# Cross attention of layer 1: the keys of all heads in ten pieces of 128 rows in place of eleven of 112

## The diff under test

`WN` = 10 pieces of P = 128 rows take the place of `VN` = 11 of `VR` = 112 in cross attention 1. The last piece has 80 rows, since 1232 = 9 x 128 + 80. The folded values are made in 20 units in place of 22, each of two pieces of the same batch; the value blocks `VX` that they are cut from get margins of 128 zeros. A tile has ten transposes and ten value products, and ScalarE's copy takes 128 partitions x 1280 columns in place of 112 x 1408. Cross attention 0 keeps its eleven pieces.

```diff
+WN = -(-SC // P)
...
-        FIRST, PROJ, PIECES = 1, 3, 11
-        PAD = VR
+        FIRST, PAD = 1, P
...
-            self.VW = sb(ctx, self.L + "VW", [VR, VN, B, D])
+            self.VW = sb(ctx, self.L + "VW", [P, WN, B, D])
...
-            self.units = [[(t // VN, t % VN) for t in (2 * u, 2 * u + 1)] for u in range(VN * B // 2)]
+            self.blocks = [sorted({P * i // self.wdt, min(P * i + P - 1, SC - 1) // self.wdt}) for i in range(WN)]
+
+            self.units = [[(t // WN, t % WN) for t in (2 * u, 2 * u + 1)] for u in range(WN * B // 2)]
...
-            self.VX = sb(ctx, L + "VX", [P, 3, 384])
+            self.VX = sb(ctx, L + "VX", [P, 3, P + self.wdt + P])
...
-                        at = self.PAD + VR * i - self.wdt * e
-                        last = T.matmul(bank(7)[0:VR, x * D:(x + 1) * D], self.VX[:, (8 * b + e) % 3, at:at + VR], self.wo[:, e, :],
+                        at = self.PAD + P * i - self.wdt * e
+                        last = T.matmul(bank(7)[:, x * D:(x + 1) * D], self.VX[:, (8 * b + e) % 3, at:at + P], self.wo[:, e, :],
...
-                (b, i), (b1, i1) = self.units[n]
-                if b == b1:
-                    last = C.copy(self.VW[:, i:i + 2, b, :], bank(7)[0:VR, :].rearrange("p (a d) -> p a d", a=2))
-                else:
-                    C.copy(self.VW[:, i, b, :], bank(7)[0:VR, 0:D])
-                    last = C.copy(self.VW[:, i1, b1, :], bank(7)[0:VR, D:2 * D])
+                b, i = self.units[n][0]
+                last = C.copy(self.VW[:, i:i + 2, b, :], bank(7).rearrange("p (a d) -> p a d", a=2))
...
-        pT = ring(ctx, "l_pT", 2, [VR, VN * P])
+        pT = ring(ctx, "l_pT", 2, [P, WN * P])
...
-                    for i in range(VN):
-                        last = T.matmul(bank(7)[:, 0:D], pT[o % 2][:, i * P:(i + 1) * P], x.VW[:, i, o % B, :],
-                                        start=i == 0, stop=i == VN - 1)
+                    for i in range(WN):
+                        n = min(P, SC - i * P)
+                        last = T.matmul(bank(7)[:, 0:D], pT[o % 2][0:n, i * P:(i + 1) * P], x.VW[0:n, i, o % B, :],
+                                        start=i == 0, stop=i == WN - 1)
...
-                    for i in range(VN):
-                        last = T.transpose(PS[0:VR, 4 * BANK + i * P:4 * BANK + (i + 1) * P], s[p % 3][:, i * VR:(i + 1) * VR], ident[:, :])
+                    for i in range(WN):
+                        n = min(P, SC - i * P)
+                        last = T.transpose(PS[0:n, 4 * BANK + i * P:4 * BANK + (i + 1) * P], s[p % 3][:, i * P:i * P + n], ident[:, :])
...
-                    C.copy(pT[p % 2][:, :], PS[0:VR, 4 * BANK:4 * BANK + VN * P]).then_inc(d_pT, 1)
+                    C.copy(pT[p % 2][:, :], PS[:, 4 * BANK:4 * BANK + WN * P]).then_inc(d_pT, 1)
```

More of the change, by code:

```diff
@@ L831, in __init__ @@
             self.M = M
-            self.VW = sb(ctx, self.L + "VW", [VR, VN, B, D])
+            self.VW = sb(ctx, self.L + "VW", [P, WN, B, D])
             self.ctxT, self.hm = sb(ctx, self.L + "ctxT", [P, 2, B * NCTX]), sb(ctx, self.L + "hm", [P, 2])
             self.cw = ((0, P), (1, DC - P))
-            self.blocks = [sorted({112 * i // self.wdt, (112 * i + 111) // self.wdt}) for i in range(VN)]
-            self.units = [[(t // VN, t % VN) for t in (2 * u, 2 * u + 1)] for u in range(VN * B // 2)]
+            self.blocks = [sorted({P * i // self.wdt, min(P * i + P - 1, SC - 1) // self.wdt}) for i in range(WN)]
+            self.units = [[(t // WN, t % WN) for t in (2 * u, 2 * u + 1)] for u in range(WN * B // 2)]
             self.need = [sorted({8 * b + j for b, i in unit for j in self.blocks[i]}) for unit in self.units]
@@ L844, in host @@
             self.w, self.vT = sb(ctx, L + "w", [P, 2 * self.inner]), sb(ctx, L + "vT", [P, self.nblk, B * NCTX])
-            self.VX = sb(ctx, L + "VX", [P, 3, 384])
-            self.ctx_s = self.VX[0:NCTX, 0:2, :].rearrange("p a n -> p (a n)").rearrange("p (b c) -> p b c", b=B)
+            self.VX = sb(ctx, L + "VX", [P, 3, P + self.wdt + P])
+            self.ctx_s = self.VX[0:NCTX, :, :].rearrange("p a n -> p (a n)")[:, 0:B * DC].rearrange("p (b c) -> p b c", b=B)
             self.wv, self.wo = self.w[:, :].rearrange("p (k n) -> p k n", k=2), self.w[:, :].rearrange("p (k n) -> p k n", k=8)
```

## What the kernel has to compute

```python
def _L1_xattn_ref(x, context, Wq, Wk, Wv, Wo, bo):      # HEADS 16, DIM_HEAD 64
    q = (x @ Wq).reshape(B, Nq, h, dh)
    k = (context @ Wk).reshape(B, Nk, h, dh)
    v = (context @ Wv).reshape(B, Nk, h, dh)
    scores = jnp.einsum('bqhd,bkhd->bhqk', q, k) * scale
    attn = jax.nn.softmax(scores, axis=-1)
    out = jnp.einsum('bhqk,bkhd->bqhd', attn, v).reshape(B, Nq, h * dh)
    return out @ Wo + bo
...
x = _layernorm(x + _L1_attn_ref(x, ...))                # a tanh recurrence over the 1024 tokens
x = _layernorm(x + _L1_xattn_ref(x, ctx_768, ...))
```

## Where the time went without the edit

| | before |
|---|---|
| time, median of 3 runs | 2274.22 us (2273.91 to 2276.14) |
| the profiled execution | 2272.53 us, span 2270.8 us |
| TensorE busy | 1748.2 us (77%) |
| VectorE busy | 1741.7 us (77%) |
| ScalarE busy | 1378.5 us (61%) |
| GpSimd busy | 885.8 us (39%) |
| mean granted TensorE clock | 0.845 |

### One profiled run, no edit

One profiled execution on the slowest core, in us unless ns is written; L12 is line 12 of the kernel. 1 busy time (PEld: TensorE's weight loads), 2 busy tenths in 40 slices (PEclk: granted clock), 3 DMA queues, 4 the chain that ended last, 5 costly groups with the idle time before them and its releaser, 6 DMA issues. The chain is left out here.

```text
span 2270.8 us, 36318 instructions
## 1 busy us (share of the span) xinstructions
PE 1748.2 (77%) x12094; PEld 1085.5 (48%) x12104; DVE 1741.7 (77%) x4446; ACT 1378.5 (61%) x3475; POOL 885.8 (39%) x983
## 2 busy tenths in 40 slices
PE   8939999999976777776566666658399999956664
PEld 4512333333335566665445444445177767733333
DVE  4668888888716888885888888874378878769997
ACT  1204666666742343343148888889999996246665
POOL 2420000000006767763333333310186586534443
PEclk9957999999977999997677777776699999966666
DMA  2001111111011000000000000001000000000000
GB/s 81 19 21 30 30 28 29 28 30 30 17 46 31 13 31 13 13 8 1 19 1 19 1 1 1 1 1 35 24 1 19 1 1 1 1 35 17 17 17 21
DMA packets 42807, 41.54 MB, mean 18 GB/s; under 512 B 16054, under 2 KB 34670, under 8 KB 42622
## 3 DMA queue, kind: packets, MB, share of 16 engines
q1 hardware_dynamic: 42622, 39.23, 6.5%
HBM read 22.03 MB, written 4.19 MB: 12 GB/s over the span
## 5 line engine op out<-in xcount | busy, mean ns | idle before, releaser
L763 ACT ACTIVATE ST<-ST,aexp 128x1 f32<-128x1 f32 x2046 | 581.6, 383 | 2.3 <-PEq L57 2.3
L597 ACT ACTIVATE PT<-PS 128x512 f32<-128x512 f32 x576 | 309.8, 597 | 219.3 <-PE PS L482 188.0
L558 DVE CUSTOM_DVE_ANT_0 junk<-PS,maskw 128x128 bf16<-128x128 f32 (+3 forms) x512 | 226.4, 486 | 33.8 <-PE PS L459 33.8
L459 PE MATMUL PS<-KT,QT 48*128 48x512 bf16 (+3 forms) x768 | 190.2, 351 | 54.1 <-DMA QT<-QS 33.0
L561 DVE TENSOR_REDUCE MX<-PS 128x1 f32<-128x512 f32 x256 | 164.5, 684 | 27.7 <-PE PS L459 24.8
L501 PE MATMUL PS<-PT,VP 128*32 128x256 f32 (+1 forms) x2560 | 184.2, 370 | 0.0
L631 POOL TENSOR_SCALAR nm<-MX 128x16 f32<-128x16 f32 x32 | 6.5, 203 | 430.9 <-DVE MX L564 430.9
L94 PE MATMUL PS<-ident,X 128*128 128x128 f32 x256 | 62.8, 334 | 143.9 <-DVE X L128 129.0
L1663 PE MATMUL PS<-L_xattn_VW,l_pT 112*128 112x256 f32 x704 | 157.4, 379 | 2.9 <-issue 2.9
L459 PEld LDWEIGHTS PS<-KT,QT 48*128 48x128 bf16 x768 | 58.4, 94 | 199.9 <-issue 80.3
L1648 PE MATMUL PS<-Q,l_xT 128*128 128x512 f32 (+1 forms) x384 | 144.0, 525 | 1.7 <-DVE l_s L1696 1.7
(11 more groups left out here) (322 smaller groups left out, 4516.7 us busy)
## 6 DMA issues: line engine op xcount, KB each, us to landing
KT<-KS SPq DMA_DIRECT2D x192, 32.0 KB, 2.0
QT<-QS SPq DMA_DIRECT2D x192, 32.0 KB, 2.0
xs<-in_x SPq DMA_DIRECT2D x8, 512.0 KB
cx<-in_x SPq DMA_DIRECT2D x32, 128.0 KB, 2.0
out<-j_xn SPq DMA_DIRECT2D x32, 128.0 KB, 1.7
QT<-NMT SPq DMA_DIRECT2D x192, 2.0 KB
f_raw<-in_L_ffn_w SPq DMA_DIRECT2D x2, 1024.0 KB, 5.3
j_raw<-in_L_ffn_w SPq DMA_DIRECT2D x2, 1024.0 KB, 5.2
```

The lines of the kernel that those rows point to most:

```text
L459: T.matmul(bank(u % 3)[:, 0:w * P], QT[i % R][rows, qt * P:(qt + 1) * P], KT[i % R][rows, k0 * P:(k0 + w) * P], start=True, stop=True).the ...
L558: V.tensor_tensor_reduce(junk[u % 3][:, 0:w * P], bank(u % 3)[:, 0:w * P], maskw[:, BANK - w * P:], 1.0, NEG, ALU.add, ALU.max, MX[i % 2][ ...
L597: C.activation(PT[n % 4][:, 2 * pr + e, 0:w], bank(3 + u % 3)[:, 0:w], ACT.Exp, scale=0.25).then_inc(e_done, 1)
L763: C.activation(self.ST[:, m, t:t + 1], self.ST[:, m, t - 1:t] if t else self.zero[:, :], ACT.Tanh, bias=self.BU[:, m, t:t + 1], scale=self ...
```

## A guess before measuring

TensorE and ScalarE were taken as nearly tied in cross attention 1, with TensorE alone full after 1904 us. Gains of 1.5, 4.7 and 5 us, about 11 us together, gave 2263 us, range 2256 to 2270.

## Measured

New time over old: 0.9962, so close to no change.

| | before | after |
|---|---|---|
| time, median of 10 runs on one chip | 2275.44 us | 2268.54 us (2264.21 to 2271.71) |
| ratio | | 0.9962, 95% interval 0.9953 to 0.9972 |
| the profiled execution | 2272.53 us, span 2270.8 us | 2269.49 us, span 2267.8 us |
| TensorE busy | 1748.2 us | 1730.0 us |

The changed kernel is 0.38% faster, 8.6 us by the ratio; the medians are 6.9 us apart, the means 8.5. The two profiled spans differ by 3.0 us only, because the changed kernel's profiled execution reached the stage 5.4 us later: the first transposes of `cross1` start at 1643.33 us before and at 1648.69 us after. So the two traces are compared by lengths from that start.

What follows compares the result with a forecast made beforehand.

Steps and rivals of the forecast that it cites:

- the price of a piece: TensorE, each tile of cross attention 1: one value product less saves 0.43 us, one transpose less 0.12, together 0.55 us.
- the last stretch: Cross attention 1 after 1904 us, only TensorE full: 9 tiles gain the full 0.55 us each, 5 us.
- The step between: Cross attention 1 up to 1904 us: gain goes by what binds, 1.5 us until 1800 us and about 4.7 us after.
- larger term: Cross attention 1, 1800 to 1904 us: TensorE's saving in some 9 tiles, capped by ScalarE's idle time, about 4.7 us.
- smaller one: Cross attention 1 until 1800 us: only ScalarE's shorter copy counts, 0.11 us in some 14 tiles, 1.5 us.
- Until 1800 us: Cross attention 1: ScalarE has no idle time, so some 14 tiles gain only 0.11 us each, 1.5 us.
- From 1800 to 1904 us: Cross attention 1: some 9 tiles gain what TensorE loses, capped by ScalarE's 4.4 us idle plus 9 x 0.11: about 4.7 us.
- After 1904 us: Cross attention 1, ScalarE's recurrence over, only TensorE full: 9 tiles gain the full 0.55 us, 5 us.
- The folding of the values: Stage from 1264 us on: two units fewer, but ScalarE sits idle 39.4 us behind VectorE's data, so nothing counted.
- The way to the other side: Cross attention 1: wider transposes cost the saved one, handovers show; 2272 us or a little over, within 0.2% (chance 0.10).

## Review

### Why the prediction was right in its outcome, and which step was not

The prediction was 2263 us with 2256 to 2270 as its range, and 11 us of gain. Measured were 2268.54 us and a ratio of 0.9962 (0.9953 to 0.9972), 8.6 us of gain. The direction held, and so did the price of a piece and the last stretch. The step between, how much of it arrives while ScalarE and GpSimd are busy, did not: its larger term was forecast at more than four times what was measured, and its smaller one came out near for a reason that was only in part the one given. The measured time lies 1.5 us inside the upper end of the range; it is the width of the range, not the sum, that covers the error.

**The main cause.** A tile has one value product and one transpose less on TensorE, 0.43 + 0.10 = 0.53 us. In 31 turns that is 16.4 us. 7.95 us of it reached the end of the stage, 5.46 of them in the last ten turns, where TensorE is the only full engine. The rest was lost, for the most part to waits, because up to the end of the recurrence two other engines set the pace as well: ScalarE with its 30 recurrence instructions a turn, and GpSimd in the turns in which it also quantizes a feed-forward weight. With the recurrence alone moved into the stage before, the kernels with and without the change were 9.83 us apart in the stage; with GpSimd's weight work alone cut to an eighth of its columns, 8.03; with both, 16.74 (17.5 us in the kernel). So GpSimd alone keeps away 6.9 us of the gain and ScalarE alone 8.7, and together they are all of what was lost.

**The price of a piece.** Forecast were 0.43 us for the product and 0.12 for the transpose. The product measured 0.42 to 0.43. The transpose gave 0.10 (eleven took 1.29 us, ten take 1.19), since a wider one costs slightly more: 0.119 us in place of 0.117. The value product of 128 rows streams in the same 379 ns an instruction at the median as that of 112. The Trainium skill, "TensorE: Matmul & The Clock Gate", section "Step-by-step: what each phase is for", says that a matmul's throughput depends on the columns streamed, and the same page of the Trainium skill, section "LDWEIGHTS (loading the stationary operand)", says that a weight load goes by its columns and not by the rows of the contraction. The trace agrees on the rows: the weight loads of the value products, 128 columns each, take 190 ns with 112 rows and with 128. On the columns it agrees in direction: the loads of the transposes, which went from 112 to 128 columns (14% more), went from 133 to 140 ns at the median (5% more). Why a load of 128 columns takes 190 ns in one place and 140 in the other, no run here shows.

**Until 1800 us**, 1.5 us were forecast, on the reading that ScalarE had no idle time and so only its shorter copy could count (0.11 us a tile). Measured were 2.5 us from the first transposes to the group at 1801.77 us. The copy did give 0.11 us (1332 to 1226 ns). But it was not what set the pace before the change. ScalarE, though never idle, lagged behind TensorE and was working the lag off: it began its copy 4.32 us behind the first transposes and 1.42 us behind the eighteenth, with most of its turns at 10.94 to 10.97 us against TensorE's 11.13 to 11.36. With the recurrence moved away, the nine turns without weight work took 101.27 us as before, so ScalarE had cost them nothing. The shorter TensorE turn then ran into ScalarE's pace, 10.83 to 10.89 us in most turns with the shorter copy. Two engines that are both 99.6 to 100% busy are tied in busy time, not in pace. With the copy made wide again 1.80 of the 2.50 us remained, so the copy was worth 0.70 and TensorE's turn the rest; that 1.5 lies near 2.5 is in part luck.

**From 1800 to 1904 us**, 4.7 us were forecast and 1.05 measured: the nine turns from the fifteenth on went from 104.06 to 103.01 us. (The forecast's own terms, nine tiles at 0.55 us under a cap of 4.4 + 9 x 0.11 = 5.4, give 4.95 and not 4.7.) This is the step that failed. The prediction said that VectorE and GpSimd have room throughout, and took ScalarE's 4.4 us of idle time there as time that a faster TensorE would give back. That idle time was ScalarE waiting for TensorE, 3.6 us of it for the transposes (ScalarE's waits from 1800 to 1906 us, kernel before):

```profile
ACT l_pT L1753 <- PE PS L1675: 3.6, 5, 1.1
ACT j_w2T L740 <- PE PS L722: 0.8, 1, 0.8
```

The transposes in turn waited for GpSimd's multiplication. GpSimd's turn of 12.05 to 12.21 us holds 3.6 to 3.7 us of weight work and one gap of 1.49 us, a round trip through VectorE that starts with GpSimd's own result; nothing in it waits for TensorE or ScalarE. Its busy share of 78% in that stretch hid this, because only four turns of the same stretch have an operation of that size: two have one of 2.8 us and the others none. The longest turn was 12.21 us before and 12.22 after, and TensorE's wait ahead of the transposes went from 0.89 to 1.43 us. The six turns with weight work (16 to 21) lost 0.55 us by the change; with GpSimd's weight work cut and the recurrence done in the stage before, in both kernels, they gained 3.23.

**After 1904 us**, 5 us were forecast for nine tiles. Eight turns gained 4.40 us and the last products 0.43, 4.8 in all. This held.

**The folding of the values**, for which nothing was counted, gave nothing, as forecast: in that stage ScalarE's copies took 1.5 us less and its wait on VectorE's data went from 39.4 to 40.5 us, and the first transposes of `cross1` start 479.7 us behind the start of the recurrence in both kernels.

**The way to the other side**, a transpose that costs as much as the one that goes and handovers that become visible, did not come about: the transposes still gave 0.10 us a tile. The waits on other engines did take gains away, but they did not make the kernel slower. The 0.55 us that turns 16 to 21 lost were lost almost wholly in the first of them (11.22 to 11.74 us), where TensorE, having come sooner to GpSimd's slow turns, waits for them; behind it each turn is within 0.01 us of what it was.

### What to carry to other kernels

In a software pipeline list the period of each turn, not the busy share of a stretch: the transposes' start times showed at once which turns stood at 12.1 us for another engine's sake and would not move. Before counting an engine's idle time as recoverable, follow its wait back through the engine that it names to the one that is never idle, and count a loop's fixed round trips as busy. Where two engines limit the same turns, removing one alone shows little (the gain went from 7.95 us to 9.83 and 8.03, and with both removed to 16.74), so the test is to remove both, in the kernel before and in the kernel after.

### What the runs showed of the hardware that had not been expected

The changed kernel's executions differ by 7.5 us (2264.21 to 2271.71), and the traces show where a large part of such a difference can arise. Between 200 and 250 us, in the self-attention, the granted clock was 1.00 before and 0.89 after, though neither kernel differs there: TensorE's clock rose to its upper level (2.4 GHz) some us later after the slow stretch at 0.50 to 0.51. Before:

```profile
150.00:200.00 50.00, 41.65 (x153) 11.23 (x153) 44.30 (x155) 7.37 (x14) 3.75 (x18) 0.51 0.15 32
200.00:250.00 50.00, 48.12 (x505) 18.37 (x501) 43.62 (x154) 34.17 (x65) 5.01 (x24) 1.00 0.14 29
```

After:

```profile
150.00:200.00 50.00, 40.54 (x141) 10.76 (x141) 43.06 (x155) 6.41 (x12) 3.77 (x18) 0.50 0.16 34
200.00:250.00 50.00, 48.44 (x467) 17.63 (x467) 40.91 (x139) 32.00 (x60) 3.77 (x18) 0.89 0.12 26
```

If the clock is 0.50 until it rises and 1.00 behind, the means put the rise near 199 us before and near 211 us after, some 12 us later (an estimate from these rows). The nine traces of this case, whose code is the same up to there, show what that costs. In the order of the rise, from 198 to 211 us, the first transposes of the first cross attention start at 711.1, 711.1, 711.2, 711.4, 712.2, 713.9, 713.5, 715.2 and 716.6 us. A late rise thus costs about 0.4 us for each us, up to 5.5 us here, and it accounts for the lag of 5.4 us with which the changed kernel's profiled execution came to the stage. What moves the rise was not found, and how much of the 7.5 us it makes in the executions without a trace isn't shown.
